# A two-layer decoder: where the first cross attention makes the keys and values of its next batch

**Trace summary.** One profiled execution on the slowest core, in us unless ns is written; L12 is line 12 of the kernel. 1 busy time (PEld: TensorE's weight loads), 2 busy tenths in 40 slices (PEclk: granted clock), 3 DMA queues, 4 the chain that ended last, 5 costly groups with the idle time before them and its releaser, 6 DMA issues.

```text
span 2150.6 us, 31748 instructions
## 1 busy us (share of the span) xinstructions
PE 1877.8 (87%) x11190; PEld 940.1 (44%) x11190; DVE 1463.8 (68%) x2387; ACT 812.8 (38%) x1249; POOL 627.3 (29%) x434
## 2 busy tenths in 40 slices
PE   7999576659989999689998899999999978999991
PEld 3444343334434444355555444444444434455550
DVE  5567776677885343567575699999999965634453
ACT  3334335452222332355454332222222243254463
POOL 2200000007997002233131033333333301144552
PEclk9999898979999999999999999999999989999996
DMA  7322001212443000020001000000000032333344
GB/s 286 118 78 78 6 8 71 78 64 76 152 172 118 1 1 3 22 70 18 21 18 32 27 19 25 19 24 20 23 24 18 24 111 84 144 117 107 129 148 148
DMA packets 52722, 145.26 MB, mean 68 GB/s; under 512 B 8826, under 2 KB 15738, under 8 KB 48384
## 3 DMA queue, kind: packets, MB, share of 16 engines
q1 hardware_dynamic: 45248, 123.26, 16.6%
q0 software_dynamic: 7360, 20.46, 3.0%
HBM read 108.03 MB, written 33.03 MB: 66 GB/s over the span
## 4 chain that ended last, share of the span: by engine, by line
PE 50%; issue 23%; DVE 14%; POOL 6%; ACT 5%; DMA 1%; POOLq 0%; DVEq 0%; ACTq 0%; SPq 0%
PE banks L119 9%; PE banks L120 9%; PE banks L121 9%; POOL e_p L1773 6%; PE banks L951 4%; PE banks L949 4%; PE banks L1409 3%; PE banks L961 2%; PE banks L963 2%; DVE resid L151 2%; DVE d_nmax L1564 1%; PE banks L1306 1%; DVE ch_lo L1039 1%; DVE bn_raw L140 1%; PE banks L1375 1%
## 5 line engine op out<-in xcount | busy, mean ns | idle before, releaser
L1773 POOL TENSOR_TENSOR e_p<-e_p,e_t 128x512 f32<-128x512 f32 x128 | 161.5, 1273 | 326.9 <-DVE e_t L2098 326.3
L949 PE MATMUL banks<-xT_hi,wc 128*128 128x512 f16 x512 | 195.1, 381 | 2.9 <-DVE c_hid L1034 1.9
L951 PE MATMUL banks<-xT_lo,wc 128*128 128x512 f16 x512 | 195.1, 381 | 0.0
L2090 DVE TENSOR_TENSOR e_p<-banks,e_cos 128x512 f32<-128x512 f32 x192 | 131.2, 683 | 13.7 <-PE banks L121 13.7
L2098 DVE TENSOR_TENSOR e_t<-banks,e_sin 128x512 f32<-128x512 f32 x192 | 131.1, 683 | 0.0
L505 POOL TENSOR_SCALAR raw<-raw 128x2048 f32<-128x2048 f32 (+2 forms) x8 | 26.8, 3350 | 316.8 <-DMA raw<-wd 279.1
L1564 DVE TENSOR_REDUCE d_nmax<-banks 128x1 f32<-128x384 f32 (+1 forms) x192 | 88.6, 502 | 42.2 <-PE banks L1377 42.1
L1034 DVE SCALAR_TENSOR_TENSOR c_hid<-banks,tern,c_silu 128x512 f32<-128x512 f32 x64 | 47.8, 746 | 98.3 <-PE banks L951 94.7
L1039 DVE TENSOR_TENSOR ch_lo<-c_hid,ch_hi 128x512 f16<-128x512 f32 x64 | 83.1, 1299 | 43.8 <-ACT ch_hi L1005 43.8
L1504 ACT ACTIVATE d_prob<-banks 128x512 f32<-128x512 f32 x160 | 93.8, 602 | 42.5 <-PE banks L1391 40.6
L1970 ACT ACTIVATE eq_hi<-banks 128x512 f16<-128x512 f32 x64 | 38.1, 597 | 174.8 <-PE banks L121 174.8
(11 more groups left out here) (387 smaller groups left out, 5052.9 us busy)
## 6 DMA issues: line engine op xcount, KB each, us to landing
raw<-wc SPq DMA_DIRECT2D x24, 1024.0 KB, 4.8
e_raw<-we SPq DMA_DIRECT2D x48, 320.0 KB, 2.9
p_raw<-wf SPq DMA_DIRECT2D x16, 768.0 KB, 5.6
wsplit<-p_cut SPq DMA_DIRECT2D x16, 768.0 KB, 4.0
f_w<-wsplit SPq DMA_DIRECT2D x16, 768.0 KB, 7.3
f_back<-ybuf SPq DMA_DIRECT2D x6, 1024.0 KB, 9.2
xT_raw<-xT SPq DMA_DIRECT2D x4, 1024.0 KB
wa_raw<-wa SPq DMA_DIRECT2D x4, 1024.0 KB, 10.5
```

The source lines that it names most:

```text
L949: nc.tensor.matmul(banks[:, w, :], wc[:, KC * w + k, bass.ts(e, P)], xT_hi[:, k, bass.ts(b, S)], start=k == 0, stop=False)
L951: last = nc.tensor.matmul(banks[:, w, :], wc[:, KC * w + k, bass.ts(e, P)], xT_lo[:, k, bass.ts(b, S)], start=False, stop=k == KC - 1)
L1773: nc.gpsimd.tensor_tensor(e_p[:, a, c, :], e_p[:, a, c, :], e_t2[:, c, :], ALU.add)\
L2090: nc.vector.tensor_tensor(e_p[:, a, c, :], banks[:, c, :], e_cos[:, c, :], ALU.mult).then_inc(e_rot, 1)
```

**Timings so far.**

| what | before |
|---|---|
| time, median of 3 runs | 2155.91 us (2155.83 to 2156.37) |
| profiled execution, its own time | 2152.35 us |
| its span | 2150.6 us |
| TensorE busy | 1877.8 us, 87% |
| VectorE busy | 1463.8 us, 68% |
| ScalarE busy | 812.8 us, 38% |
| mean granted TensorE clock | 0.959 |

**Task.**

```python
def _L0_xattn_ref(q, latent_kv, Wq, Wkv_expand, Wout):
    qp = q @ Wq.T
    kv = latent_kv @ Wkv_expand.T
    k, v = jnp.split(kv, 2, axis=-1)
    ...                      # split into heads
    scores = jnp.einsum('bhqd,bhkd->bhqk', qh, kh) * inv_sqrt_d
    scores = jnp.where(causal, scores, jnp.finfo(scores.dtype).min)
    attn = jax.nn.softmax(scores, axis=-1)
    out = jnp.einsum('bhqk,bhkd->bhqd', attn, vh)
    return out.transpose(0, 2, 1, 3).reshape(b, sq, H) @ Wout.T

x = _layernorm(x + _L0_attn_ref(x, ...), axis=-1)
x = _layernorm(x + _L0_xattn_ref(x, ctx_512, ...), axis=-1)
x = _layernorm(x + _L0_ffn_ref(x, ...), axis=-1)
...                          # the same three parts in layer 1
```

**Change tried.**

`keys_values(b + 1)` on TensorE moves from the end of batch b to the middle of it, between the second and the third query block (blocks 1 and 2) that it makes for the next batch, behind a wait for the third softmax tile to have read bank 4. On ScalarE and VectorE the cuts are divided into `keys` and `vals`: `keys(b + 1)` comes ahead of the cuts of the attention output (on ScalarE also ahead of `shift(2)` and `shift(3)`), `vals(b + 1)` stays behind them. Key cuts on VectorE wait for the four key cuts of ScalarE, value cuts for all six. What is computed and the number of operations stay the same.

```diff
--- before.py
+++ after.py
@@ -664,6 +664,8 @@
                 if not final:
                     query(b + 1, 0)
                     query(b + 1, 1)
+                    pe.wait_ge(b_cent, ST * b + 3)
+                    keys_values(b + 1)
                 else:
                     tensor_turn(pe, 1, 0, 2, 2)
                     tensor_turn(pe, 1, 1, 3, 2)
@@ -680,9 +682,6 @@
                 else:
                     pe.wait_ge(ln_lo, NT + ST)
                 values(b)
-                if not final:
-                    pe.wait_ge(b_cent, ST * (b + 1))
-                    keys_values(b + 1)
 
             pe.wait_ge(w_b, 6)
             pe.wait_ge(ln_lo, NT)
@@ -696,13 +695,15 @@
             out(B - 1)
 
         def scalar_b(act):
-            def keys_values(b):
+            def keys(b):
                 act.wait_ge(b_kv, b + 1)
                 act.nop()
                 for i in range(4):
                     r = slice(HD * i, HD * i + HD)
                     nc.scalar.mul(kbd_hi[r, :, i, :], banks[r, 4, 0:256].rearrange("p (m l) -> p m l", m=KC), 1 / WS)\
                         .then_inc(b_kvhi, 1)
+
+            def vals(b):
                 for a in range(2):
                     r = slice(64 * a, 64 * a + 64)
                     nc.scalar.mul(vbd_hi[r, :, a, :], banks[r, 5, :].rearrange("p (c a d) -> p c a d", a=2, d=HD)[:, :, a, :],
@@ -765,6 +766,8 @@
                     scalar_high(act, 1, 2, 2)
                     scalar_high(act, 1, 3, 3)
                 high(3)
+                if not final:
+                    keys(b + 1)
                 if not first:
                     shift(2)
                     shift(3)
@@ -772,13 +775,14 @@
                     act.wait_ge(b_pv, KC * b + m + 1)
                     nc.scalar.copy(bo_hi[:, m, :], banks[:, 2 + m % 2, :]).then_inc(b_ohi, 1)
                 if not final:
-                    keys_values(b + 1)
+                    vals(b + 1)
                 if not first:
                     ternary(2)
                     ternary(3)
 
             act.wait_ge(b_cleared, 4)
-            keys_values(0)
+            keys(0)
+            vals(0)
             for m in range(KC):
                 query(0, m)
             batch(0)
@@ -797,15 +801,18 @@
                 vec.wait_ge(b_added, b * ST + t + 1)
                 vector_stats(vec, step, b * ST + t)
 
-            def keys_values(b):
+            def keys(b):
                 for i in range(4):
                     r = slice(HD * i, HD * i + HD)
-                    vec.wait_ge(b_kvhi, 6 * (b + 1))
+                    vec.wait_ge(b_kvhi, 6 * b + 4)
                     nc.vector.scalar_tensor_tensor(
                         out=kbd_lo[r, :, i, :], in0=banks[r, 4, 0:256].rearrange("p (m l) -> p m l", m=KC), scalar=1 / WS,
                         in1=kbd_hi[r, :, i, :], op0=ALU.mult, op1=ALU.subtract).then_inc(b_kvlo, 1)
+
+            def vals(b):
                 for a in range(2):
                     r = slice(64 * a, 64 * a + 64)
+                    vec.wait_ge(b_kvhi, 6 * (b + 1))
                     nc.vector.scalar_tensor_tensor(
                         out=vbd_lo[r, :, a, :], in0=banks[r, 5, :].rearrange("p (c a d) -> p c a d", a=2, d=HD)[:, :, a, :],
                         scalar=1 / WS, in1=vbd_hi[r, :, a, :], op0=ALU.mult, op1=ALU.subtract).then_inc(b_kvlo, 1)
```

**Forecast.** No single engine is saturated; a chain across ScalarE, VectorE and TensorE between batches sets the pace. Gains of 2.35 us twice and 3.4 us once sum to 8.1 us: 2155.9 - 8.1 = 2147.8, predicted 2148 us, between 2144 and 2152.5.

**Effect.** Change in run time: -0.50%.

| what | before | changed |
|---|---|---|
| time, median | 2155.87 us (2151.47 to 2158.20, 6 runs) | 2143.99 us (2142.44 to 2147.26, 6 runs) |
| ratio to before, 95% interval | | 0.9950 (0.9937 to 0.9962) |
| profiled execution, its own time | 2152.35 us | 2142.44 us |
| its span | 2150.6 us | 2140.7 us |

A forecast was written before the change was run, and what follows sets the result against it.

The forecast's parts named there:

- TensorE's moved products are free: Middle of a batch: the moved key and value products fit TensorE's 4.94 us idle ahead of the third transpose, costing nothing.
- The 4.88 us from the last output cut to the last value cut shrink to 0.96: End of each batch: only value cuts stay behind the last low output cut, about 0.96 us in place of 4.88.
- The key cuts of ScalarE delay the later batches by 1.57 us: Later batches: ScalarE's key cuts stand ahead of two weight passes and delay the output cut and everything behind by 1.57 us.
- In the first batch the forecast was 0.5 us: First batch, no weight passes, VectorE idle 1.65 us before its output cut: key cuts delay that cut some 0.5 us.
- The next scores and products cost what they did before: TensorE's scores and products after the move: the sum has no term for a clock change, named only as a risk.
- The strongest way to a slower end: Output products after shifted pauses: 16 to 20 more slow matmuls per batch, about 4 us each in three batches; slower 0.05.
- 3.4 were forecast: First batch's transition: gain of 4.88 - 0.96 - 0.5 = 3.4 us.
- 2.35 us each: Each of the two later batches' transitions: gain of 4.88 - 0.96 - 1.57 = 2.35 us.

**Why the prediction was right on the mechanism and short on the size.**

A cut here splits an f32 result into its f16 halves: ScalarE writes the high half, VectorE the low one. The body of a batch is the stretch from its first softmax step to its last probability cut.

**The main cause.** Before, the last value cut of the next batch came 4.87 us behind the last cut of the attention output. TensorE's products for the next keys and values were done only when the output cuts nearly were; then came ScalarE's six cuts (2.35 us), and only behind all of them VectorE's six (2.65 us). Now keys and key cuts are done earlier, two value cuts of VectorE are left behind the last output cut, and the way is 0.86 us. Three transitions give 3 x 4.01 = 12.0 us. Of this 0.40 + 1.74 + 1.74 = 3.9 us are paid back, because the moved key cuts hold the output cuts back (in batch 0 VectorE's own, in the later two those of ScalarE). The 8.1 us that remain are the share of the order of work. They equal the forecast to a tenth because its small misses cancel (0.86 for 0.96, 1.74 for 1.57, 0.40 for 0.5 us). Moving TensorE's products alone took only 0.60 us off each transition (2151.77 us in all, ratio 0.9987), dividing the cuts alone 0.80 us (2150.71 us, 0.9974); only products and key cuts moved together take off 4.01.

**TensorE's moved products are free: right.** The forecast put them into an idle time of 4.94 us. The body of batch 1 with them is 41.33 us, before 41.58 and 41.60; with the products alone moved it was 41.34.

**The 4.88 us from the last output cut to the last value cut shrink to 0.96: right,** 0.85 or 0.86 were measured at every transition.

**The key cuts of ScalarE delay the later batches by 1.57 us: right in kind, short by 0.17 us.** The first output cut waits 4.96 us and not 3.22, that is 1.74 us more. With the key cuts of ScalarE put into its idle time ahead of the third probability cut, the wait was 3.22 us again. In the first batch the forecast was 0.5 us and 0.40 were measured: 2.05 us from the last probability cut to the first output cut, which are 0.24 us of waiting and VectorE's 1.77 us of key cuts, and not 1.65.

**The next scores and products cost what they did before: this is the step that failed.** The sum took every duration on TensorE as given, and the forecast named the clock only as a risk. The change shifts TensorE's pauses, and the matmuls that run at 1.2 GHz (a granted clock of 0.50) are others than before:

- Ahead of the scores of batch 1 TensorE idled 5.26 us before, and they ran at 0.50; now it idles 2.36 us and they run at 1.00, and the wait for them is 1.74 us, not 3.00. That is 1.25 us gained, in both profiles of the change. The idle time alone does not settle it: with ScalarE's key cuts put one step earlier still, TensorE idled the same 2.36 us and the scores ran at 0.55, with the wait at 3.00 us again.
- The value products of batch 1 ran at 1.00 before and show 0.50 and 0.71 in the two profiles of the change: the output cuts spread over 4.88 and 4.11 us, not 3.60. That is 1.3 and 0.5 us lost.
- In batch 2 the last output products of the batch in front come later: TensorE idles 5.21 us ahead of them and not 4.53, VectorE waits 1.75 us for the last one in both profiles of the change, 0.70 before, and the granted clock of the 16 us around them is 0.79, before 0.89. That is 1.07 us lost in the body (43.17 us, before 42.10).

The strongest way to a slower end that the forecast named, slow output products after shifted pauses, thus happened, but cost 1.07 us and not 4 us per batch, and in one batch of three.

Transition by transition the forecast therefore fits less well than its sum. Paired profile by profile, the first one gained 4.9 and 6.6 us where 3.4 were forecast, the second 1.2 and 2.0 and the third 1.2 and 1.2 us where 2.35 each were. With the change made at the first transition alone, and the cuts only divided at the two later ones, the way from the first softmax step of batch 0 to the first hidden product of the next part took 229.7 us, no longer than with the full change; the kernel took 2145.48 us (ratio 0.9956). So the traces do not show that the moves at the later two transitions gain more than the clock gives or takes from kernel to kernel.

**The sum, 8.1 us against 11.9: the missing part lies mostly outside of the stretch that the change touches.** From the first softmax step of batch 0 to the first hidden product of the next part, the two profiles of before took 237.2 and 239.4 us and the two of the change 229.9 and 229.6 us: 7.3 and 9.7 us, 8.5 us on average (the whole spans differ by 9.9 and 13.4 us). That this lies close to the forecast is in part luck: 1.7 of the 2.4 us between the two pairs is one body of batch 0, which took 33.47 and 35.58 us in two profiles of the kernel before and 33.45 and 33.90 in those of the change, and the shifts of the clock above cancel in part. A further 3.1 and 3.5 us come between the first and the last issue of the last part's weight loads, some 1.4 ms later, where the program is the same and the granted clock is 0.99 instead of 0.96 (107.1 us in both, before 110.2 and 110.6). The rest of the program moves by 0.5 us against the gain in the first pair and 0.2 us with it in the second. That the later 3 us are clock the records bear out: in the same 653 matmuls TensorE is busy 94.20 us and not 96.92. That they belong to the change is not settled. Two profiles of it and one of the variant with earlier key cuts had them; the kernels with the products moved alone, the cuts divided alone and the first transition changed alone had not, though the last of these starts that stretch at 1738.4 us, earlier than the changed kernel does (1740.9 and 1739.1). The measured 2143.99 us lie on the lower edge of the forecast range, 2144 to 2152.5 us, and a second measurement gave 2141.26 us. So the direction and the chain were right, and the size was too small by a third or more.

The Trainium skill, "TensorE: Matmul & The Clock Gate", Part 1, says that a gate sets the clock by how busy TensorE has been recently, and that the point of the switch varies from run to run. The traces here agree that it varies: the kernel before in two profiles gave 33.47 us at a mean granted clock of 0.90 and 35.58 us at 0.81 for the same body of batch 0.

**What to carry to other kernels.**

- Look for work whose inputs are ready long before its place in the order, and count only what stands between the last producer and the next consumer. Four fifths of that way went (4.01 of 4.87 us), though the engines did the same work.
- Where several engines hand such work on, moving one engine's part, or dividing it without moving it, gives little (0.6 and 0.8 us of 4.0 per transition here). Its pieces have to be moved on all engines, and each into an idle time of its own: put ahead of long passes instead, 1.57 us of ScalarE's cuts cost 1.74 us per batch.
- Add an allowance for TensorE's clock for each stretch in which pauses shift, in both directions (as an estimate from this case 1 to 2 us: 1.25 us were gained, 0.5 to 1.3 and 1.07 us lost), and read two profiles of each kernel before a difference of 2 us in a stretch is put down to the change.

**What the runs showed of the hardware.**

- The way from the last output cut to the last value cut repeats to 0.01 us from profile to profile (4.87 / 4.88, 0.85 / 0.86 us), while a stretch with much TensorE work beside it moves by 2.1 us with nothing changed (33.47 us at a mean granted clock of 0.90, 35.58 us at 0.81).
- A cut of a quarter of the partitions is not cheaper than one of half of them: four ScalarE cuts of 32x256 took 1.57 us, 0.39 each, and two of 64x256 took 0.78 us, 0.39 each; on VectorE 1.77 / 4 = 0.44 and 0.87 / 2 = 0.44 us. The block-diagonal layout of the keys pays for four.
- After the same idle time of 2.36 us the same score matmuls ran at 1.00 in the changed kernel and at 0.55 in the variant with the key cuts one step earlier, 1.74 against 3.00 us of waiting. There the value products in front of the idle time had begun at 0.51, in the changed kernel they ran at 1.00.
- The same stretch of the program 1.4 ms behind the change took 107.0 to 107.1 us at a granted clock of 0.99 in three profiles and 110.2 to 111.4 us at 0.94 to 0.96 in five. Whether a shift of 7 to 10 us early in the program sets this is not shown: one kernel with such a shift had the slower pattern.
